# A graph attention layer's edges: running maximum and sums moved from node tables at dynamic addresses to a ring

## The edit

The target's score is spread by pair ahead of the loop (`adst`, by matmuls against a one-hot of the pair's block). The running maximum is one scan over the pairs of a half, with the last pair of the half before as its first column; a fence of -3e38 restarts it where the block changes. The weighted sums live in a ring of 16 pairs; each half's 8 are sent to DRAM with their maxima, and `l3_finish` loads the last pair of each block and combines it with the node's own edge. The wide compare (`turned`) and the wide product of features and weights are made in 4 parts each. Waits count on one register per half, local columns of the one-hot matrices come from a small staged buffer, and the first two steps and the last body stand outside the loop.

```diff
 def l3_edges
-                def have(m, b, blocks):
-                    for q in range(PAIRS):
-                        last = nc.scalar.copy(now[:, b, q, :], flat(seg[:, bass.ds(blocks[q], 1), :]))
...
-                def write(m, b, blocks):
-                    act.wait_ge(raised, m + 1)
-                    for q in range(PAIRS):
-                        act.wait_ge(written, 8 * m + (q + 1))
-                        act.sem_inc(writing, 1)
-                        nc.scalar.copy(flat(seg[:, bass.ds(blocks[q], 1), HEADS:]), by_pair(run[:, b, 1:])[:, :, q]).then_inc(written, 1)
...
+                        act.wait_ge(falls, at)
+                        nc.scalar.copy(ring[:, PAIRS * b:PAIRS * b + PAIRS, W:].rearrange("p q k -> p k q"), run[:, b, :, 1:])
...
+                        nc.scalar.copy(new[:, b, :, 0:HEADS], adst[:, bass.ds(R * PAIRS * i + PAIRS * (h + 2), PAIRS), :]).then_inc(had, 1)
...
-                    nc.vector.tensor_scalar(turned[:, b, :], locs[:, s, :], number[:], None, ALU.is_equal).then_inc(turned_hot, 1)
+                        for k in range(0, HALF * P, 4 * P):
+                            last = nc.vector.tensor_scalar(turned[:, b, k:k + 4 * P], locs[:, s, k:k + 4 * P], number[:], None, ALU.is_equal)
+                        last.then_inc(turned_hot, 1)
...
-                    lp.link(nc.vector.tensor_tensor(cand[:].rearrange("p k q -> p q k"), best[:], now[:, b, :, HEADS:], ALU.max))
...
+                    nc.vector.tensor_copy(cand[:, :, 0:1], run[:, 1 - b, :, PAIRS:])
...
+                    nc.vector.tensor_tensor_scan(flat(run[:, b]), flat(fences_h[:]), flat(cand[:]), 0.0, ALU.add, ALU.max).then_inc(raised, 1)
...
-                    nc.vector.tensor_tensor(f, f, bc(heads(rows[:, h])[:, :, :, HEAD_DIM:HW], [P, HALF, HEADS, HEAD_DIM]), ALU.mult).then_inc(weighted, 1)
+                        for t in range(0, HALF, 4):
+                            f, w = features(rows[:, h, t:t + 4]), heads(rows[:, h, t:t + 4])[:, :, :, HEAD_DIM:HW]
+                            last = nc.vector.tensor_tensor(f, f, bc(w, [P, 4, HEADS, HEAD_DIM]), ALU.mult)
+                        last.then_inc(weighted, 1)
...
-                    for q in range(PAIRS):
-                        a = agg[:, bass.ds(blocks[q], 1), :].rearrange("p b (h k) -> p (b h) k", h=HEADS)
-                        dve.wait_ge(added, 16 * n + (2 * q + 1))
-                        nc.vector.tensor_tensor(a, a, bc(factor[:, b, q, :].unsqueeze(2), [P, HEADS, HW]), ALU.mult).then_inc(added, 1)
...
-                        nc.vector.tensor_tensor(a, a, sums(q).rearrange("p (h k) -> p h k", h=HEADS), ALU.add).then_inc(added, 1)
+                        dve.wait_ge(kept[(h + 2) % R], ring_at)
+                        dve.wait_ge(factors, at)
+                        for q in range(PAIRS):
+                            to, was = PAIRS * b + q, (PAIRS * b + q - 1) % (2 * PAIRS)
+                            dve.wait_ge(added[(q - 1) % PAIRS], at)
+                            nc.vector.tensor_tensor(wide(ring[:, to, 0:W]), wide(ring[:, was, 0:W]), bc(factor[:, b, q, :].unsqueeze(2), [P, HEADS, HW]), ALU.mult).then_inc(scaled[q], 1)
...
+                            nc.vector.tensor_tensor(ring[:, to, 0:W], ring[:, to, 0:W], sums(q), ALU.add).then_inc(added[q], 1)
...
+                        sp.dma_start(running3[:, bass.ds(R * PAIRS * i + PAIRS * h, PAIRS), :], ring[:, PAIRS * (h % 2):PAIRS * (h % 2) + PAIRS, :]).then_inc(kept[h], 16)

 def l3_finish
+                for first in range(0, NB, KB):
+                    pairs = nc.values_load_multi_w_load_instructions(
+                        last_pair[0:1, first:first + KB], engines=[ENG.SP], min_val=0, max_val=NPAIR,
...
+                    for k in range(KB):
+                        sp.dma_start(agg[:, first + k:first + k + 1, :], running3[:, bass.ds(pairs[k], 1), :]).then_inc(loaded, 16)
...
+                ch.link(nc.vector.tensor_tensor(most[:], ran, own, ALU.max))
...
+                nc.vector.tensor_tensor(sums, sums, each(of_run), ALU.mult)
+                ch.link(nc.vector.tensor_tensor(own_rows, own_rows, each(of_self), ALU.mult))
+                ch.link(nc.vector.tensor_tensor(sums, sums, own_rows, ALU.add))
+                ch.link(nc.vector.tensor_tensor(heads(x[:]), heads(x[:]), sums, ALU.add))
```

More of the change, by code:

```diff
@@ L151, in gnn_kernel @@
             l1_edges(nc, c, ins, blk_a, table1, rows, tab3, keep, loc_by_src, running)
[L152 to L164, removed]
+        with nc.sbuf_tensor([P, NB, W], F32) as agg:
+            c["agg"] = agg
+            l1_finish(nc, c, ins, table1, running, last_pairs)
+            l2_nodes(nc, c)
+            l2_edges(nc, c, blk_a)
+            l2_finish(nc, c, ins)
+        with nc.sbuf_tensor([P, NB, 2 * HEADS], F32) as seg:
+            with nc.sbuf_tensor([P, NTX], F32) as final, nc.sbuf_tensor([P, NPX], F32) as fence, nc.sbuf_tensor([P, NPX, HEADS], F32) as adst:
+                load_order_by_dst(nc, qtab, lists, idx, loc, final, fence[:])
+                l3_nodes(nc, c, ins, seg, adst, qtab[1:2, :])
+                l3_edges(nc, c, adst, final, fence[:], loc_rows, fences, running3)
+            l3_finish(nc, c, ins, seg, running3, last_pairs_b)
         store_phase(nc, x_sb, out)
@@ L198, in whole_and_tail, with rank_phase @@
     return full, tail
-def rank_phase(nc, ins, c, blk_a, blk_b, last_pairs, runs, unsorted, rows, listed, by_loc, no_by_loc, ordered, qtab):
+def rank_phase(nc, ins, c, blk_a, blk_b, last_pairs, last_pairs_b, runs, unsorted, rows, listed, by_loc, no_by_loc, ordered, qtab):
     es = ExitStack()
@@ L1752, in _ @@
                 sp.wait_ge(stored, 32)
+            @block.gpsimd
+            def _(pool):
+                nc.gpsimd.iota(number[:], [[1, 1]], base=0, channel_multiplier=1, allow_small_or_imprecise_dtypes=True).then_inc(numbered, 1)
+                pool.wait_ge(numbered, 1)
+                pool.wait_ge(blocks_in, 16)
+                nc.gpsimd.tensor_copy(is_block[:], of_block[:]).then_inc(numbered, 1)
+                pool.wait_ge(numbered, 2)
+                nc.gpsimd.tensor_scalar(is_block[:], is_block[:], number[:], None, ALU.is_equal).then_inc(matched, 1)
             @block.scalar
@@ L1760, in _ @@
                     bias=st["nmr"][:, bass.ds(b, 1)], scale=st["rstd"][:, bass.ds(b, 1)]))
+                act.wait_ge(score_turned, 1)
+                for k in range(HEADS):
+                    nc.scalar.copy(score_rows[:, k, :], psW[0:NB, k * P:(k + 1) * P]).then_inc(score_kept, 1)
+                for k in range(HEADS):
+                    for half in range(2):
+                        act.wait_ge(spread_out, 2 * k + half + 1)
+                        nc.scalar.copy(adst[:, half * NC_:(half + 1) * NC_, k:k + 1].rearrange("p q o -> p (q o)"), psD[:, half, 0:NC_]).then_inc(spread_kept, 1)
             @block.tensor
@@ L1767, in _ @@
                 mm_tensor(nc, pe, m, c["ident"], [wT[:]])
+                pe.wait_ge(tabled, 1)
+                for k in range(HEADS):
+                    last = nc.tensor.transpose(psW[0:NB, k * P:(k + 1) * P], seg[:, :, k], c["ident"][:])
+                last.then_inc(score_turned, 1)
+                pe.wait_ge(matched, 1)
+                for k in range(HEADS):
+                    pe.wait_ge(score_kept, k + 1)
+                    for half in range(2):
+                        if k:
+                            pe.wait_ge(spread_kept, 2 * k + half - 1)
+                        nc.tensor.matmul(psD[:, half, 0:NC_], score_rows[:, k, :], is_block[:, half * NC_:(half + 1) * NC_], start=True, stop=True).then_inc(spread_out, 1)
             @block.vector
@@ L1833, in l3_edges @@
-        got, loc_got, mark_got = (got0, got1, got2, got3), (loc0, loc1, loc2, loc3), (mark0, mark1, mark2, mark3)
-        sums = lambda q: psA[:, q // 3, (q % 3) * W:(q % 3 + 1) * W]
[L1835 to L1844, removed]
+        (staged, gathering, loc_staged, numbered, cleared, blank, blanked, hot, turned_hot, packs, packs_turned, climb, topped, tops_turned, selected,
+         tops_summed, had, missing, lifted, shifted, sloped, raised, renewed, dropped, falls, factors, expanded, scored, leaked, zed,
+         weights, weighted, turning) = (sem() for _ in range(33))
@@ new lines, in l3_edges, with lead, inside @@
+        got, loc_got, mark_got, kept = ([sem() for _ in range(R)] for _ in range(4))
+        summed, scaled, added = [sem() for _ in range(3)], [sem() for _ in range(PAIRS)], [sem() for _ in range(PAIRS)]
+        sums = lambda q: psA[:, q // 3, (q % 3) * W:(q % 3 + 1) * W]
+        wide = lambda b: b.rearrange("p (h k) -> p h k", h=HEADS)
+        C = 3
+        def lead(eng, semaphore, ahead):
+            if C > ahead:
+                eng.sem_inc(semaphore, C - ahead)
+        def inside(i, h, ahead):
+            return not isinstance(i, int) or 0 <= R * i + h + ahead < NH
@@ L1846, in l3_edges, with over_bodies, at_half @@
+        def over_bodies(eng, step, first):
```

(119 more changed lines are left out.)

354 lines of the change are left out of this document (168 added, 186 removed).

## The computation

```python
src = concatenate([edge_index[0], loop]);  dst = concatenate([edge_index[1], loop])
h = (x @ W.T).reshape(N, H, OUT)
a_src = (h * att_src).sum(-1);  a_dst = (h * att_dst).sum(-1)
alpha = leaky_relu(a_src[src] + a_dst[dst], 0.2)
amax = segment_max(alpha, dst, num_segments=N)
ex = exp(alpha - amax[dst])
w = ex / segment_sum(ex, dst, num_segments=N)[dst]
out = segment_sum(h[src] * w[:, :, None], dst, num_segments=N)
return out.reshape(N, H * OUT) + bias
```

## Where the time went without the edit

| | |
|---|---|
| median of 3 runs | 12551.67 us (12540.25 to 12553.28) |
| profiled execution: its own time / its span | 12526.16 us / 12524.3 us |
| mean granted TensorE clock | 0.707 |
| busy: TensorE / VectorE / ScalarE / GpSimd | 49% / 55% / 16% / 56% |
| from 10000 to 11000 us (layer 3's edges): TensorE / VectorE / ScalarE / GpSimd | 778.35 / 673.02 / 160.20 / 769.93 us |
| same stretch: granted clock, DMA share | 0.62, 0.29 |
| first line of `l3_finish` on VectorE | 12488.06 us |

### One profiled run, no edit

How to read it: one execution, slowest core, us unless ns; L and a number is a source line. 1 busy time by engine, 2 the same in 40 slices (tenths; PEclk the granted TensorE clock), 3 DMA queues, 4 the chain that set the end, 5 groups by cost and what they waited for, 6 DMA issues and landing times. The chain is left out here.

```text
span 12524.3 us, 153127 instructions
## 1 busy us (share of the span) xinstructions
PE 6137.1 (49%) x36088; PEld 5507.2 (44%) x36089; DVE 6873.8 (55%) x23465; ACT 1950.9 (16%) x4929; POOL 6967.1 (56%) x6978
## 2 busy tenths in 40 slices
PE   1004343344333333888888622323324377777775
PEld 0003333333233333666666512323223277777775
DVE  4983222223688887767767532222222566666665
ACT  0002222222122221222222100000000111111111
POOL 0006777777100003777777537777773277777775
PEclk9997666666666666999999856666665566666665
DMA  0304555545322233555555712222223122222226
GB/s 19 118 11 148 159 158 157 160 157 162 101 77 76 76 77 90 151 151 151 153 148 153 137 43 54 54 54 54 54 54 29 54 72 73 74 70 73 73 71 61
DMA packets 1188314, 1191.29 MB, mean 95 GB/s; under 512 B 263868, under 2 KB 984081, under 8 KB 1187892
## 3 DMA queue, kind: packets, MB, share of 16 engines
q0 software_dynamic: 250368, 580.54, 18.9%
q1 hardware_dynamic: 937520, 607.41, 17.3%
q10 hardware_dynamic: 132, 0.83, 0.0%
HBM read 843.48 MB, written 344.68 MB: 95 GB/s over the span
## 5 line engine op out<-in xcount | busy, mean ns | idle before, releaser
L912 POOL DMA_INDIRECT buf<-node_rows,buf x3504 | 3573.9, 1020 | 1378.8 <-issue 1049.0
L1331 POOL DMA_INDIRECT buf<-node_rows_ln,buf x1728 | 1717.4, 994 | 564.1 <-issue 492.5
L607 POOL DMA_INDIRECT edge_rows_by_src<-buf x1728 | 1673.2, 968 | 551.0 <-issue 526.2
L926 PE MATMUL psum<-buf 128*128 128x129 f32 x3456 | 648.7, 373 | 1614.1 <-DMA buf<-node_rows,buf 1614.1
L926 PEld LDWEIGHTS psum<-buf 128*128 128x128 f32 x3456 | 630.4, 286 | 1632.6 <-issue 1174.1
L936 DVE TENSOR_TENSOR buf<-buf,psum 128x129 f32 x864 | 251.4, 291 | 1577.8 <-PE psum L926 1470.1
L942 PE MATMUL psum<-buf 128*128 128x128 f32 x1728 | 370.2, 371 | 1284.8 <-DVE buf L905 1284.8
L1333 POOL IOTA buf<- 128x1 f32 x1 | 0.1, 126 | 1698.5 <-POOLq L1180 1698.5
L1969 PE MATMUL psum<-buf 128*128 128x132 f32 x3456 | 658.3, 376 | 479.8 <-DVE buf L2039 479.8
L942 PEld LDWEIGHTS psum<-buf 128*128 128x128 f32 x1728 | 300.0, 197 | 1305.1 <-issue 1305.1
L1969 PEld LDWEIGHTS psum<-buf 128*128 128x128 f32 x3456 | 640.4, 286 | 528.6 <-issue 528.6
(11 more groups left out here) (303 smaller groups left out, 12932.6 us busy)
## 6 DMA issues: line engine op xcount, KB each, us to landing
buf<-edge_rows_by_src SPq DMA_DIRECT2D x114, 1056.0 KB, 8.4
buf<-edge_rows_by_src SPq DMA_DIRECT2D x110, 1024.0 KB
buf<-in_edge_attr SPq DMA_DIRECT2D x864, 128.0 KB
buf<-loc_rows_by_dst SPq DMA_DIRECT2D x112, 512.0 KB
buf<-loc_rows_by_src SPq DMA_DIRECT2D x110, 512.0 KB, 5.3
buf<-node_rows,buf POOLq DMA_INDIRECT x3504
running_sums<-buf SPq DMA_DIRECT2D x108, 512.0 KB, 3.4
edge_rows_by_src<-buf SPq DMA_DIRECT2D x139, 260.0 KB, 2.6
```

What stands on the lines that cost most here:

```text
L607: nc.gpsimd.indirect_dma_start(rows, bass.IndirectOffsetOnAxis(ap=at[:, h, t:t + 1], axis=0), st[:, h, t, :], None).then_inc(scattered[h], 16)
L912: nc.gpsimd.indirect_dma_start(rows[:, t, 0:used], None, table, bass.IndirectOffsetOnAxis(ap=stage[:, t:t + 1], axis=0)).then_inc(sem, 16)
L926: last = nc.tensor.matmul(ps[:, q // 3, (q % 3) * W:(q % 3) * W + width], oh[:, 2 * q + s, :], rows[:, 2 * q + s, 0:width], start=(s == 0) ...
L1331: nc.gpsimd.indirect_dma_start(xn[:, j, t, :], None, table1, bass.IndirectOffsetOnAxis(ap=stage[:, j // 4, at:at + 1], axis=0)).then_inc(g ...
```

## A guess before measuring

Two close limits were taken to bound layer 3's edge loop: gathers at 22.4 us per half, a serial loop at 20.8 us plus restarts. Saving 140 us, giving back 60 us, net 80 us gained: 12470 us, range 12350 to 12580 us.

## On the chip

Change in run time: +0.65%.

The changed kernel is slower. It took 12628.69 us (median of 8 runs, 12606.71 to 12642.67) against 12546.59 us of the kernel before on the same chip: a ratio of 1.0065, 95% interval 1.0054 to 1.0076, or 82 us. Forecast were 12470 us, with 12350 to 12580 us as the range. The profiled execution took 12627.26 us with a span of 12625.1 us and a mean granted TensorE clock of 0.702 (before: 0.707).

A forecast was written before the change was run, and what follows sets the result against it.

The forecast's parts named there:

- the gathers at 22.4 us per half: Layer 3's edge loop: ring of row gathers busy nearly all the time, each 1.097 us plus 0.30 between two, 22.4 us per half.
- a serial loop through TensorE: Layer 3's edge loop: TensorE, ScalarE and VectorE in series, one spread of scores starting 20.75 us after the last, plus restarts.
- 1.3 us per half: Layer 3's edge loop: expected saving per half, times 108 halves, 140 us.
- Restarts: Where layer 3's loop body restarts: VectorE stands still for 2.71 us; VectorE savings count only as they make restarts less late.
- Four parts let gathers in: Wide product in layer 3's loop: four short parts let gathers in between, lowering the gather limit to about 16 x 1.25 = 20.0 us.
- The 21.8 us of the forecast: Layer 3's edge loop: expected time per half, not 20.0 us, because the serial loop keeps its matmuls.
- VectorE and ScalarE work: Layer 3's loop: VectorE loses block-number loads, one small operation and dynamic addresses, 1 us per half; ScalarE loses 16 copies, off the path.
- The last stage: After layer 3's loop: sums return by 49 loads (issue 34 us), 50 us in all; one more pass of 6.7 us; together 60 us.

## Review

### Why the prediction was wrong

**What bounds the loop.** I named two limits beside each other, the gathers at 22.4 us per half and a serial loop through TensorE at 20.75 us plus restarts. The serial loop's 20.75 us came from two neighbouring spreads in a row of steps at the high clock. This step failed: the serial loop was mis-sized. Of steps 3 to 100 of the kernel before, 58 take 24.10 us, because TensorE's clock is granted low for more of their matmuls, and the mean is 22.90 us; in the changed kernel the matmuls of a long half take 18.9 us, in place of 15.6 us in a short one. Twenty spreads in a row show both lengths; the prediction put all that lies above 20.75 us down to restarts, for which it showed a pause of 2.71 us.

**The main cause of the measured outcome** is that the edge loop gained nothing where 1.3 us per half were forecast: 108 spreads took 2511.0 us from the first to the last in place of 2486.6, so 24 us were lost where 140 were to be gained, while the new last stage cost 46 us and the layers ahead came 38 us later. With 12 gathers per half in place of 16, the mean step of the changed kernel stayed as it was (23.27 against 23.31 us), so the gathers did not set it. The mean step of the steady loop went up from 22.90 to 23.31 us, though each kind of step became shorter (20.74 to 20.65 us, 24.10 to 23.94 us). With the step lengths of before and the shares of after, the mean would be (17 x 20.74 + 4 x 22.0 + 77 x 24.10) / 98 = 23.4 us: the shift from 29 short steps of 98 to 17 costs about 0.5 us per half, and the shorter steps give 0.1 back.

That this shift comes from how the step's length and timing lie against the clock's changes, and not from more work, is shown by adding work: with a useless memset of 0.22 us in every half, the steps became 0.1 to 0.2 us longer and the kernel 50 us faster than the changed one (ratio to the kernel before 1.0025 in place of 1.0065, 32 short steps of 98), with the gathers as they were. With the product as one instruction again, 0.2 us less of VectorE, it became 97 us faster (0.9988; long and short steps alternate, mean 22.32 us); there the gathers became shorter too, so two things changed. Both more and less work on the serial loop do better than the changed kernel's. The shares also move a little without any change of the loop: with the old loop untouched and only the small list ahead added, 31 steps of 98 were short in place of 29, and the kernel took 22 us less. What decides when the clock falls and rises is not shown by these runs. The Trainium skill, "TensorE: Matmul & The Clock Gate", section "What's actually happening", says that a clock gate passes 1.2 or 2.4 GHz by how busy the array was of late; the granted clock agrees with the two levels, 0.50 in a whole spread of a long step and 1.00 in the matmuls of the maximum's candidates in a short one.

**Restarts.** The prediction counted the pause of 2.7 us at each restart of the loop body as time that the change would partly save. Its removal came as foreseen (0.18 us stood before the compare at a restart), but in a long step VectorE waits more than 2 us for the spread anyway. With a useless scan of 3.08 us put back at every restart, a long step took 24.00 us against 23.94; it cost only in short steps, and made them rarer (4 of 98), some 26 us in all by the medians and 47 us in the loop of the two profiled executions. So the pauses did not raise the clock either, and their removal was worth something, but less than their length.

**Four parts let gathers in.** This step failed outright. The prediction let gathers in between the parts and so put a gather at 0.95 us. In four parts the product is 2.46 us of unbroken VectorE work, and in each of 90 halves one gather ended 0.8 us after the fourth part and took 2.5 to 3.7 us (median 3.2). In the changed kernel with one product of 2.27 us, one gather ended 0.8 us after that and took 2.3 to 3.0 us (median 2.6), and the mean of all gathers went from 1.112 to 1.081 us. The parts added 0.2 us to the serial loop and made the held gather longer. For the compare they worked: the gather beside it went from 1.56 to 1.19 us. The Trainium skill, "SBUF — State Buffer", section "Who interferes with whom", says that a `tensor_tensor` with both inputs in SBUF contends with GpSimd's reads, and calls the shared port pair an exclusive lock; it also reports a probe in which `tensor_tensor` did not stall DMA. The trace agrees with the contention (2.99 us for a gather that takes 0.94 where nothing disturbs it), and not with that probe. Whether it is this lock that holds the gather is not shown: if a hold ended with each instruction, a gather could have gone on between two of the parts, and none did. So the limit of the gathers was 22.6 us and not 20.0, which the changed kernel with only half of the spread's matmuls shows: mean step 22.59 us, VectorE waiting 2.9 us per half for rows. The 21.8 us of the forecast could not be had even with a much lighter serial loop.

**VectorE and ScalarE work.** The estimate of 1 us per half less on VectorE was about right in the additions (0.73 to 0.77 us per pair went to about 0.65) and, as far as the runs show, worth little: VectorE waits more than 2 us for the spread in a long step. In all, long steps became 0.16 us shorter and short ones 0.09. That ScalarE's 16 copies were off the path fits this small gain, but no run tests it alone.

**The last stage.** 60 us were forecast for the return of the sums and one more pass, 46.4 us were measured in the two traces. The loads are issued in 42.69 us, where the prediction took 34 us from layer 1's, and end 50 us after the last addition; the term was right in its parts, but the kernel before also had some 15 us between the last addition and the first pass, which the sum did not take off.

**The earlier layers** were not in the forecast at all, and began layer 3's edges 38.3 us later. By the end of layer 0 they were 21 us late, and GpSimd's 1728 scatters there, at 0.982 us in place of 0.968, make 23 us. All six kernels with the new layer 3 show part of it (15 to 38 us), and in all six those scatters take 0.98 us; the kernel before with only the early list and buffer shows none (9911.1 against 9908.8 us, scatters 0.969 us). The other five began layer 3's edges 15 to 30 us late, so at least 15 us go with the new code; how much of the rest belongs to the one execution is not known. What in the new code does it stays open. The forecast left these layers out of its sum without a reason.

### What to carry to other kernels

Where one serial chain through TensorE sets a loop, list the length of many iterations, not of one or two: two lengths with two granted clocks mean that the mean depends on their shares, and a saving of 0.1 us per step went here with a loss of 0.5. Try the loop with a tenth or two of a microsecond more and less on the chain before judging a change by its time. Before splitting an instruction to let another engine in, look whether short back-to-back instructions of the same kind let it in anywhere, and when sums are moved out to DRAM, price the load of the last ones as serial issue: 49 loads took 43 us.

### What the runs showed of the hardware that was not expected

- At the same work, layer 3's matmuls of one half took 15.6 or 18.9 us by the granted clock, and the sequence was regular: 17 short steps of 98 in the changed kernel, 32 with a memset of 0.22 us more per step, strict alternation (20.73 and 23.65 us) with a product 0.2 us shorter.
- During short steps the fall of the clock comes earlier in the spread from step to step: the spread takes 6.25, 6.46, 6.61 us in steps of 20.65 us, and 5.99, 6.24, 6.52 us in steps of 20.77 us. The longer step slips out of the good position sooner, but in the kernel with it the long steps also end sooner, after four or five in place of about twenty.
- Four products back to back (2.46 us) held a gather of GpSimd until 0.8 us after the last of them in each of 90 halves, as one product of 2.27 us did in each of 94; the gather took up to 3.7 us in place of 0.94. Four compares back to back lengthened a gather by 0.2 to 0.3 us.
- Scatters on GpSimd took 0.968 us in one program and 0.982 us in another (means of 1728), with the same code for them.
